# Linear-attention half with the gates spread over two stages, Q, K and V projections in the later part, and the second LayerNorm normalised by GpSimd

### What is the reference?

```python
x = x + linear_attention(layernorm(x), Wq, Wk, Wv, Wo)   # phi(q), phi(k), running sums over tokens, 16 heads
x = x + ffn(layernorm(x))
x = x + softmax_attention(layernorm(x))                  # with biases, ALiBi, causal
x = x + ffn(layernorm(x))
# phi(u) = softplus(u) + 1e-6
# ffn: over the 8 batches in order, for all 1024 tokens side by side
#   f = sigmoid(x_t wf + c uf + bf); i = sigmoid(x_t wi + c ui + bi); g = tanh(x_t wc + c uc + bc)
#   c = f * c + i * g
# h = tanh(x wo + c_last uo + bo)
```

### What was edited?

In the linear half the gate units of batch b - 1 are split: units 0 to 7 stay in the stage (steps 94 to 141), and units 8 to 11 go to the next stage (steps 0 to 47). The output projection comes first in a stage (turn at 8, product at 12), then LN1's turn at 20; Q and K are at 54 and 74, V at 66, LN2's turn at 62 and wo at 82. The last stage keeps twelve gates at 68 to 139, with LN2's turn at 54 and wo at 59, and has four gates of the batch before it in its early steps. LN2 of all batches but the last is normalised by GpSimd. The state is split into high and low parts in halves. phi of q takes one VectorE instruction in place of two. Four weight splits move from stage -1 to stage 0, and setting the mask rows and the state with them. The softmax half's order is as it was.

```diff
     for stage in range(-2, B + 1):
+        if phase == 1 and 1 <= stage:
+            TURNS.append((phase, "o", stage - 1))
         if 0 <= stage + 1 < B:
             TURNS.append((phase, "ln1", stage + 1))
+        if phase == 2 and 1 <= stage:
+            TURNS.append((phase, "o", stage - 1))
         if 1 <= stage:
-            TURNS += [(phase, "o", stage - 1), (phase, "ln2", stage - 1)]
+            TURNS.append((phase, "ln2", stage - 1))
 NORMS = []
...
 def by_vector(phase, which, b):
 
     if phase == 1:
-        return which == 2 or b < 2
+        return b == B - 1 if which == 2 else b < 2
     return (which, b) in ((1, 0), (2, B - 1))
+GATE_STEPS = 6
+LATE_GATES = {unit: 94 + GATE_STEPS * unit for unit in range(8)}
+EARLY_GATES = {8: 0, 9: 24, 10: 32, 11: 42}
+LAST_GATES = {unit: 68 + GATE_STEPS * unit for unit in range(12)}
+
+
+def gates_from(b):
+
+    if b == B:
+        out = [(B - 1, unit, k) for unit, k in LAST_GATES.items()]
+    else:
+        out = [(b - 1, unit, k) for unit, k in LATE_GATES.items()]
+    out += [(b - 2, unit, k) for unit, k in EARLY_GATES.items()]
+    return [g for g in out if 0 <= g[0] < B]
+
+
+def turns_from(b):
+
+    return {"o": 8, "ln1": 20, "ln2": 54 if b == B else 62}
+
+
+def xw_from(b):
+    return 59 if b == B else 82
+
+
+QK_FROM, V_FROM, O_FROM = (54, 74), 66, 12
+SOFTPLUS = ((59, 60, 61), (66, 67, 69), (79, 80, 81), (85, 87, 89))
...
-        WS = [flat(ON[:, 4 * n:4 * n + 4, :]) for n in range(2)]
+        WS = [flat(XT2[n][:, :, :]).bitcast(F32) for n in range(2)]
...
-                if unit == 0 and first == 0:
-                    pe.wait_ge(sem["state_split"], w.next("state_split"))
+                if first == 0 and (unit == 0 or unit == 6 and 0 < gb < B - 1):
+                    pe.wait_ge(sem["state_split"], w.next("state_split", 2 if gb == B - 1 else 1))
...
-            def fill(phase, b, k):
+            def fill(b, k):
                 nb, pb = b + 1, b - 1
+                at = turns_from(b)
+                if batch_in(pb):
+                    if at["o"] <= k < at["o"] + 4:
...
+                    if O_FROM <= k < O_FROM + 8:
+                        c, n = (k - O_FROM) // 2, (k - O_FROM) % 2
+                        if k == O_FROM:
+                            drain_general()
+                        if n == 0:
+                            held["bank"] = general_for("dve", "x3_done1")
+                        mm = by_token(held["bank"], O_, XT1, c, (n,))
...
-                    if 1 <= k <= 4:
-                        part, n = (k - 1) // 2, (k - 1) % 2
-                        if k == 1:
-                            pe.wait_ge(sem[f"ln_low{phase}"], 4 * norms_to(phase, "ln1", nb))
+                    if at["ln1"] <= k < at["ln1"] + 4:
...
-                    for e, k0 in ((0, 5), (1, 29)):
+                    for e, k0 in enumerate(QK_FROM):
...
-                    for c0, k0 in ((0, 25), (2, 37)):
-                        if k0 <= k < k0 + 4:
...
-                    if 13 <= k <= 16:
...
-                    if 17 <= k <= 24:
...
+                    if V_FROM <= k < V_FROM + 8:
...
-                    if 54 <= k <= 57:
...
+                if batch_in(pb):
+                    if at["ln2"] <= k < at["ln2"] + 4:
...
-                    if 59 <= k <= 66:
...
+                    if xw_from(b) <= k < xw_from(b) + 8:
...
-                    if 68 <= k < 140:
-                        unit, piece = (k - 68) // 6, (k - 68) % 6
-                        if piece == 0:
+                for gb, unit, k0 in gates_from(b):
+                    if k0 <= k < k0 + GATE_STEPS:
+                        if k == k0:
                             held["bank"] = general_for("act", "gate")
-                        gate_piece(unit, held["bank"], 2 * piece, 2 * piece + 2)
+                        gate_piece(gb, unit, held["bank"], 2 * (k - k0), 2 * (k - k0) + 2)
...
+            def state_half(half):
+
+                if half:
+                    act.wait_ge(sem["gate_used"], w.next("gate_used"))
+                at = slice(half * CH, (half + 1) * CH)
+                nc.scalar.copy(CP[0][:, :, at], CS[:, :, at]).then_inc(sem["state_high"], 1)
...
+                    if k == 92 and b < B:
+                        act.preload_act_table_set("exp_and_others")
+                for gb, unit, k0 in gates_from(b):
+                    if k == k0 + GATE_STEPS:
+                        gate_tanh(unit, general_of["act"].pop(0)[:, :])
+                if k == 55 and batch_in(b - 2):
+                    state_half(1)
+                if k == 139 and batch_in(pb) and b < B:
+                    state_half(0)
...
-                step(dve.tensor_scalar(t, t, 0.0, PHI_EPS, ALU.max, ALU.add))
-                dve.tensor_tensor(KF[nb % 2][:, r // 2, :] if r % 2 else t, t, U, ALU.add).then_inc(sem["phi_done"], 1)
+                if r % 2:
+                    step(dve.tensor_scalar(t, t, 0.0, PHI_EPS, ALU.max, ALU.add))
+                    dve.tensor_tensor(KF[nb % 2][:, r // 2, :], t, U, ALU.add).then_inc(sem["phi_done"], 1)
+                else:
+                    dve.scalar_tensor_tensor(out=t, in0=t, scalar=0.0, in1=U, op0=ALU.max, op1=ALU.add
+                                             ).then_inc(sem["phi_done"], 1)
...
+                        if k == 41:
+                            dve.sem_inc(sem["stat2_1"], 1)
+                    if by_vector(1, 2, pb) and k in (45, 47, 49, 51):
                         if k == 45:
                             dve.wait_ge(sem["xt_dve"], turned_before(1, "ln2", pb))
-                        normalise(1, XR, (45, 47, 48, 50).index(k))
-                    if k in (56, 58):
-                        turned_in(XT2, (k - 56) // 2)
-                    if k in (88, 106, 124, 142):
-                        gates(1, (k - 88) // 18)
+                        normalise(1, XR, (45, 47, 49, 51).index(k))
+                if k == 53 and batch_in(b - 2):
+                    gates(1, 3)
+                if batch_in(pb) and k in (at["ln2"] + 2, at["ln2"] + 4):
+                    turned_in(XT2, (k - at["ln2"] - 2) // 2)
+                if batch_in(nb):
+                    if k in range(V_FROM + 2, V_FROM + 10, 2):
+                        plain_values_in(nb, (k - V_FROM - 2) // 2)
+                    if k in (63, 71, 83, 92):
+                        phi(nb, (63, 71, 83, 92).index(k))
+                if b == B and k in (88, 106, 124, 142):
+                    gates(1, (k - 88) // 18)
+                if batch_in(pb) and b < B and k in (117, 135):
+                    gates(1, (k - 117) // 18)
                 if batch_in(fb):
-                    at = k + 56 if fb == 1 else k
-                    if 62 <= at < 70:
-                        if at == 62:
+                    stats = 26 if fb == 1 else 99
...
+                    if fb == 0 and k == stats + 15:
                         for c in range(4):
                             normalise(0, XA, c)
+                    if fb == 1 and k in (64, 66, 84, 86):
+                        if k == 64:
+                            dve.wait_ge(sem["xt_dve"], turned_before(1, "ln1", fb))
+                        normalise(0, XA, (64, 66, 84, 86).index(k))
...
-                if b == -1 and k == 80:
-                    split_weights(8, 4, [WS[r % 2] for r in range(4)], 2)
+                if b == 0 and k in (10, 14, 28, 46):
+                    split_weights(8, 4, [WS[r % 2] for r in range(4)], 2, ((10, 14, 28, 46).index(k),))
+                if b == 0 and k == 50:
+                    set_mask_rows()
+                if b == 0 and k == 118:
                     set_state()
-                    set_mask_rows()
 
...
+            def state_half_low(b, half):
+                pool.wait_ge(sem["state_high"], 2 * b + half + 1)
+                at = slice(half * CH, (half + 1) * CH)
+                pool.tensor_tensor(CP[1][:, :, at], CS[:, :, at], CP[0][:, :, at], ALU.subtract
+                                   ).then_inc(sem["state_split"], 1)
...
-                if fb == 1:
-                    layer_norm(1, 1, XA, fb)
+                    layer_norm(1, 2, XR, pb)
+                if batch_in(b - 2):
+                    state_half_low(b - 2, 1)
                 if batch_in(nb):
                     split_q(nb, 0)
-                if batch_in(pb):
-                    layer_norm(1, 2, XR, pb)
+                if batch_in(b):
+                    chunks_low(b, 0)
                 if batch_in(nb):
                     split_q(nb, 1)
-                if batch_in(fb) and fb != 1:
+                if batch_in(fb):
                     layer_norm(1, 1, XA, fb)
-                if batch_in(b):
-                    chunks_low(b, 0)
                 if batch_in(pb) and pb < B - 1:
-                    state_low(1, pb)
+                    state_half_low(pb, 0)
 
```

(107 more changed lines are left out.)

51 lines of the change are left out of this document (25 added, 26 removed).

### What does the profiler show before the change?

How to read it: one execution, slowest core, us unless ns; L and a number is a source line. 1 busy time by engine, 2 the same in 40 slices (tenths; PEclk the granted TensorE clock), 3 DMA queues, 4 the chain that set the end, 5 groups by cost and what they waited for, 6 DMA issues and landing times.

```text
span 2551.4 us, 58447 instructions
## 1 busy us (share of the span) xinstructions
PE 2128.6 (83%) x24737; PEld 1221.0 (48%) x24838; DVE 1689.3 (66%) x3766; ACT 1264.4 (50%) x2041; POOL 782.0 (31%) x658
## 2 busy tenths in 40 slices
PE   3558988888797886748889999999999999998963
PEld 1346565655565564424345444454444544444432
DVE  5546474656656454348878788788787888777327
ACT  2414334343424211213676667766677666766713
POOL 2132323414143011144424335243362432412110
PEclk8789989999999988877999999999999999999977
DMA  3201010101011011134414233142331322213063
GB/s 97 66 18 43 26 51 18 62 24 51 18 35 35 18 51 47 37 110 113 117 44 121 72 84 118 41 120 76 85 117 35 117 59 76 76 35 124 12 231 132
DMA packets 131541, 179.28 MB, mean 70 GB/s; under 512 B 9121, under 2 KB 95137, under 8 KB 131281
## 3 DMA queue, kind: packets, MB, share of 16 engines
q1 hardware_dynamic: 129104, 175.02, 22.6%
q10 hardware_dynamic: 2176, 0.52, 0.1%
HBM read 97.40 MB, written 77.59 MB: 69 GB/s over the span
## 4 chain that ended last, share of the span: by engine, by line
PE 63%; DVE 22%; ACT 7%; issue 4%; POOL 2%; DMA 1%; SPq 0%; DVEq 0%; POOLq 0%; ACTq 0%
PE general L893 11%; PE general L579 10%; PE out_of_heads L767 9%; DVE maxima L1443 8%; PE scores L722 6%; PE general L565 4%; PE general L904 4%; PE general L545 3%; PE turned_scores L736 3%; PE out_of_heads L653 3%; PE out_of_heads L663 2%; PE scores L611 2%; PE general L553 2%; PE out_of_heads L787 1%; PE scores L671 1%
## 5 line engine op out<-in xcount | busy, mean ns | idle before, releaser
L1443 DVE TENSOR_REDUCE maxima<-scores 128x1 f32<-128x512 f32 (+3 forms) x1536 | 795.3, 552 | 228.9 <-PE scores L698 117.8
L1092 ACT ACTIVATE probs_turned<-turned_scores 128x512 f32<-128x512 f32 x1152 | 679.6, 601 | 354.7 <-PE turned_scores L698 181.4
L722 PE MATMUL scores<-k_stacks,q_stacks 59*128 59x512 bf16 (+3 forms) x1536 | 444.4, 335 | 59.2 <-DVE maxima L1443 51.6
L736 PE MATMUL turned_scores<-q_stacks,k_stacks 61*128 61x512 bf16 (+3 forms) x1536 | 436.1, 329 | 9.4 <-ACT probs_turned L1092 9.4
L722 PEld LDWEIGHTS scores<-k_stacks,q_stacks 59*128 59x128 bf16 x1536 | 124.1, 94 | 285.8 <-DVE maxima L1443 218.1
L1765 POOL TENSOR_TENSOR ln_low<-ln 128x512 bf16<-128x512 f32 x128 | 138.4, 1088 | 286.6 <-DVE ln L1425 262.6
L1744 POOL TENSOR_SCALAR ln<-x_for_attention,ln_mean_var,ln_rstd 128x256 f32<-128x256 f32 x104 | 127.9, 1239 | 187.9 <-DVEq L1532 96.6
L1680 POOL TENSOR_TENSOR state_low<-state_doubled,state_high 128x2048 bf16<-128x2048 f32 x14 | 57.0, 4068 | 363.0 <-ACT state_high L1025 363.0
L1019 ACT ACTIVATE gate_tanhs<-general,feature_vectors 128x512 f32<-128x512 f32 x96 | 66.0, 687 | 204.4 <-PE general L579 200.2
L1408 DVE TENSOR_SCALAR reciprocals<-scores 128x16 f32<-128x16 f32 x64 | 11.1, 173 | 224.4 <-PE scores L671 224.3
L767 PE MATMUL out_of_heads<-probs_turned,values 128*17 128x512 f32 (+3 forms) x1536 | 154.6, 498 | 0.0
(11 more groups left out here) (252 smaller groups left out, 5347.8 us busy)
## 6 DMA issues: line engine op xcount, KB each, us to landing
x_after_attention<-x_residual SPq DMA_DIRECT2D x16, 1024.0 KB, 5.3
x_times_wo<-x_wo_out SPq DMA_DIRECT2D x64, 256.0 KB, 2.1
q_stacks<-q_stack SPq DMA_DIRECT2D x64, 256.0 KB, 4.7
k_stacks<-k_stack SPq DMA_DIRECT2D x64, 256.0 KB, 4.9
x_for_attention<-in_x SPq DMA_DIRECT2D x8, 1024.0 KB, 5.5
x_residual<-in_x SPq DMA_DIRECT2D x8, 1024.0 KB, 5.4
x_for_attention<-x_after_attention SPq DMA_DIRECT2D x8, 1024.0 KB, 5.5
ffn_h<-x_times_wo SPq DMA_DIRECT2D x32, 256.0 KB, 6.1
```

Source lines behind the costliest of these rows:

```text
L722: mx = pe.matmul(bank_s[:, first * P:(first + tiles) * P], QS[at_s:at_s + QROWS, r, i * P:(i + 1) * P], KS[at_s:at_s + QROWS, r, k0 * P:(k ...
L736: ex = pe.matmul(bank_t[:, first * P:(first + tiles) * P], KS[at_t:at_t + KROWS, r, j * P:(j + 1) * P], QS[at_t:at_t + KROWS, r, i0 * P:(i ...
L1092: nc.scalar.activation(PR[:, s % SLOTS, :], TB[s % 2][:, :], ACT.Exp).then_inc(sem["ex_taken"], 1)
L1443: r = dve.tensor_reduce(MP[:, gg % 2, g, at:at + 1], max_bank[m][:, first * P:(first + tiles) * P], AX.X, ALU.max)
```

### How fast was the old version?

| what | value |
|---|---|
| median time, three runs | 2549.57 us |
| the profiled execution's own time (its span) | 2551.4 us |
| busy over the span: PE, DVE, ACT, POOL | 83%, 66%, 50%, 31% |
| chain that ended last: PE, DVE, ACT, issue | 63%, 22%, 7%, 4% |
| copies of the state's high part (L1025), one at the end of each of stages 1 to 7: first and last start | 306.7 us, 989.2 us |

### What happened to the run time?

Run time went down by 3.4%.

| | before | after |
|---|---|---|
| median time | 2549.14 us (4 runs) | 2463.23 us (2459.11 to 2464.84, 4 runs) |
| profiled execution, span | 2551.4 us | 2457.3 us |
| ratio | 1 | 0.9662, 95% interval 0.9649 to 0.9676 |

The change saves 86 us, or 3.4%. The profiled execution of after is that of the shortest of its four runs, so its 94 us less than before is more than the medians give.

The account below looks back on a forecast made before the run. TensorE was taken to bound the linear half without being full. About 60 us less over seven stages, 5 less from the weight splits and 5 back in the last stage made 60 less: 2490 us, 2450 to 2530 in eight of ten.

Parts of the forecast that it names:

- Eight to nine microseconds a stage: Linear half: gates in steps without fill bring back half of TensorE's idle time, 8 to 9 us a stage, about 60 us.
- Relief of VectorE by LN2's move: Linear half's stages: LN2's normalising, 5.4 us a stage, leaves VectorE; GpSimd needs 10.1 us for it and has room.
- The weight splits, 5 us: Stage -1: moving the weight splits out of it may give 5 us more.
- The last stage, 5 us back: Last stage: four more gate units mostly hide, as TensorE was busy for only 28.5 of 55 us; 5 us lost.
- The strongest way to the other side: Seven stages: GpSimd's normalising comes too late for LN2's turn, TensorE waits some 10 us each; 2565 us; slower 0.11.

### Why was the prediction right, and where its sum fell short?

The prediction was 2490 us, in a range of 2450 to 2530; the kernel took 2463. The direction and the mechanism that it put first hold: TensorE bounds this half but has holes in each stage, and gates laid into the holes are done for next to nothing. This is the main cause, shown by undoing it: with all twelve gates of a batch back in its own stage (three matmuls a step in place of two) and everything else as changed, the kernel took 2547.6 us against 2463.2, the whole gain. A stage of that kernel took 119.7 us and one of the changed kernel 108.5, and TensorE's wait for VectorE's masked scores in five stages was 29.3 us against 13.9. With the order of the work changed alone, and LN2, phi and the weight splits as they were, the kernel took 2473.3 us, 75.6 less than before.

**Eight to nine microseconds a stage.** Stages 2 to 6 became shorter by 8.1 us each (116.1 to 107.9). The prediction took all of it as idle time that comes back, half of 15 to 18 us; in these stages it was 15.8. In the traces idle time fell by 6.4 us a stage and busy time by 1.7 us, while the granted clock rose from 0.95 to 0.99 (full is 2.4 GHz, the other level 1.2 GHz). The two parts are uncertain by about 1 us: in five stages before, 5.5 us of the idle time are 35 short pieces without a cause on record, which may be matmuls that the trace lacks. In the kernel before, a stretch with TensorE busy for 4.2 of 10 us was followed by one with a granted clock of 0.58; in the stage of the changed kernel that was cut in the same way, the early part has 1.00 throughout. The Trainium skill, in "TensorE: Matmul & The Clock Gate", Part 1, says that "the default state is throttled, and activity releases the throttle". The trace agrees in these two stages: the low clock comes behind the hole and is gone where the hole is filled.

**Relief of VectorE by LN2's move.** This step failed. The prediction counted the 5.4 us a stage taken off VectorE as part of what lets TensorE run on. With LN2 put back on VectorE alone the kernel took 2466.2 us, 3 us more and not told apart from the changed one, and TensorE's wait for masked scores in five stages was 13.9 us either way. With LN2 moved alone, in the old order, this wait was 30.7 us, against 28.9 before. So the order sets it: it halved with gates ahead of the masked scores and came back without them. Over those stages VectorE was 58% busy before, though in the stretch in which TensorE was busy for 4.2 of 10 us VectorE was busy for 9.8. What the move gives in these stages, at most 1.1 us each, is lost again in stage 7, which has no Q, K and V of a following batch to do first: there TensorE waits 7.5 us for GpSimd, and the stage takes 97.1 us in place of 90.9 with LN2 on VectorE. GpSimd took 1320 ns for each instruction against VectorE's 676. The Trainium skill, in "GPSIMD Engine Reference", section 8, has VectorE about twice as fast for elementwise work, and the trace agrees with a ratio of 1.95.

**The weight splits, 5 us.** Moving them out of the stage ahead of the first chunk was put at 5 us. With the splits put back alone the kernel took 2469.0 us, 5.7 more, which is near that, though the intervals of the two overlap. The first masked scores came 19.7 us earlier than before the change, and 13.8 of these are lost with the splits put back; 7.5 are left at the end of stage 1, since VectorE does the same work beside the first chunks and TensorE waits longer at their starts (12.6 against 8.5 us).

**The last stage, 5 us back.** The prediction put 5 us on the four gate units more that this stage gets. This step failed in sign. From the last masked scores to the first maximum the kernel became 13.9 us shorter, although this stretch has these units. In the kernel with the gates back in their own stage, which has none of them here, it took 153.9 us against 151.4, so they cost nothing that can be seen. The whole gain lies ahead of LN2's turn, which began 48.7 us after the last masked scores before and 33.6 us after them now. Before, the chain ran through the whole state's copy and low part ahead of the low part of the attention's output. Then TensorE waited 17.1 us: a small product for the softmax half's value bias stood ahead of LN2's turn in its order, and VectorE split that product's weights only after its work on LN2:
```profile
989.18 1.91 ACT state_high L1025
991.16 4.05 POOL state_low L1680
995.21 1.86 POOL attention_out_low L1707
1002.02 7.69 PE general L565 x48
1022.96 1.23 DVE w_low L1357
1024.82 1.24 DVE w_low L1357
1026.81 1.44 PE general L565 x6
1028.25 0.87 PE general L545 x8
```
```profile
L565 PE MATMUL general<-w_high,attention_out_low 128*128 128x256 bf16 x4 | 1.4, 409 | 17.1 <-DVE w_low L1357 17.1
```
The change also puts that split and that product behind LN2's turn (steps 60 and 91 in place of 50 and 52), which the prediction did not price. After, the chain there is gates, the output projection's 48 matmuls, and LN2's turn (x8):
```profile
910.81 3.47 PE general L612 x16
919.19 5.41 PE general L598 x48
937.71 1.05 PE general L578 x8
```
The output projection begins 15.1 us after the last masked scores in place of 22.4, and LN2's turn 13.1 us after the projection's end in place of 18.5. The projection itself took 5.4 us in place of 7.7, at a granted clock of 1.00 against 0.69. That can't be credited to the change: with LN2 moved alone in the old order it took 5.4 us too, and 7.1 to 8.1 us in the kernels with LN2, phi's old form, or all the other parts put back. How the rest divides between these edits was not tried one by one.

The prediction also left out the other side of the shift: stage 1 has eight gate units instead of twelve. With the gates back in their stage, stage 1's copy came 13.9 us later. So the four units that wander from each stage to the next are saved in stage 1 and cost nothing in the last. By stretches the prediction had 60 us less in the stages, 5 less at the start and 5 more at the end; the profiles show 55.8, 19.7 and 13.9 us less, and 4.7 in the softmax half as scatter. The end is the term that was most mis-sized, by 19 us; the median time fell 26 us further than forecast. Of what the start won, about half is paid back in the stages.

**The strongest way to the other side.** GpSimd's LN2 comes too late for its turn: this was priced at 10 us in each of seven stages, and at 2565 us with the gain lost. That sum doesn't follow from its terms: 70 us more than 2550 are 2620, and 70 more than 2490 are 2560. In the changed kernel, which turns LN2 eight steps later than before, TensorE waits 2.0 us a stage for it (9.8 in five stages) and 7.5 us in stage 7. In the old order with only LN2 moved, it waits 3.2 us a stage and the kernel took 2575.7 us, 25.6 more than before. So the mechanism is real, and the wait is smaller with the later turn.

Not tried: the old places of Q, K and V with gates in the following stage. The gates still read the buffer of LN2's turned parts then, which the output projection used to overwrite in those steps. What the later Q, K and V are worth apart from making room is therefore open. That they bring little by themselves is suggested by the kernel with all gates in their own stage: it has them late, and its time is that of before (ratio 0.999), with its gates packed more densely.

### What carries over to other kernels?

Where an in-order engine bounds the time but shows holes, look for work of an earlier pipeline stage that can be put in just the steps of the holes; here some 10 us of matmuls a stage cost next to nothing there, and part of the clock that had fallen behind the hole came back too. Taking work off the engine that it waits for was worth 3 us at the median here, not told apart from nothing, since the order of the work set the wait. Price such a shift at both ends of the pipeline: what leaves the first stage is saved, and what arrives in the last one is free if that stage waits for something else. Look there, too, for a small product of the next part of the program that holds an in-order engine up.

### What did the runs show of the hardware?

GpSimd multiplied a 128x1024 fp32 tile by a mask of one value per partition in 2.84 us, and added a constant and multiplied by the same mask in one instruction in 1.12 us: the form with two operations was 2.5 times faster. The prediction had not seen that the change held this. These are the line's answers of before and after:
```profile
L1715 POOL TENSOR_SCALAR probs_turned<-qk_block,mask_even_odd x16: 2832/2843/3812, 57.2 to 709.5; 128x1024 f32<-128x1024 f32 x16
```
```profile
L1788 POOL TENSOR_SCALAR probs_turned<-qk_block,mask_even_odd x16: 1117/1118/1210, 49.7 to 667.4; 128x1024 f32<-128x1024 f32 x16
```
With the old form back in the changed kernel it is 2.84 us again, so the surroundings aren't the cause. Here it is worth little: 8.2 us by the medians together with VectorE's extra instruction, of which a part is scatter, and 0.4 us in each of stages 2 to 6, as GpSimd has slack.
